# First stage of a metaformer kernel: constants, frame and clearing stores issued in pieces between the groups' transfers

### What does this kernel compute?

```python
x = x + conv_ref(_ln_c(x), w_off, b_off, w_dcn, b_dcn, gamma, beta)
# in conv_ref:
om = _conv3x3(x, w_off, b_off)                      # 27 channels
offset = jnp.concatenate([om[:, :9], om[:, 9:18]], axis=1)
mask = jax.nn.sigmoid(om[:, 18:27])
# bilinear samples of x at the offset places (zero outside the image), times mask,
# multiplied by w_dcn, batch norm, relu
t = to_tokens(x)
t = t + moe(_ln_t(t), router_w, w1, b1, w2, b2)     # 8 experts, top 2
```

### Which lines change?

The identity is loaded first and has a semaphore of its own; the offset weights, their bias and the fold matrix have another. The clearing of the offset weights' tile is signalled apart and comes earlier on VectorE. The other 14 constants are issued two at a time behind the transfers of groups 1 to 7, the frame stores behind those of groups 8 and 9, one clearing store of the spare rows behind each group from 10 on. The loop of SyncE is unrolled. Each engine waits only for what it uses next.

```diff
-        CONSTS = 19
+        CONSTS = 14
...
+                sp.dma_start(ident[:], ident_in).then_inc(ident_loaded, 16)
                 load(0, 0)
                 load(1, 1)
-                for dst, src in ((ident[:], ident_in), (fold[:], fold_in), (gy[:], grid_y), (gx[:], grid_x),
-                                 (iota[:], iota_in), (before[:], before_in), (rowat[:], first_in), (sums[:], sums_in),
-                                 (block_end[:], block_end_in), (token_at[:], token_in), (row_at[:], row_in), (wdcn[:], w_dcn),
-                                 (rws[:], router), (bdcn[:], b_dcn), (gam[:], gamma), (bet[:], beta)):
-                    sp.dma_start(dst, src).then_inc(consts_in, 16)
-
-                sp.wait_ge(zeroed, 1)
+                sp.wait_ge(woff_zeroed, 1)
                 for h in range(HALVES):
                     sp.dma_start(woff[:, h, :, :, 0:OFFS].rearrange("p a b j -> p (a b) j"),
-                                 w_off[:, h]).then_inc(consts_in, 16)
-                sp.dma_start(boff[0:OFFS, :], b_off).then_inc(consts_in, 16)
-
-                for b in range(B):
+                                 w_off[:, h]).then_inc(woff_loaded, 16)
+                sp.dma_start(boff[0:OFFS, :], b_off).then_inc(woff_loaded, 16)
+                sp.dma_start(fold[:], fold_in).then_inc(woff_loaded, 16)
+
+                def load_consts(i):
+
+                    for dst, src in ((before[:], before_in), (gy[:], grid_y), (gx[:], grid_x), (iota[:], iota_in),
+                                     (rowat[:], first_in), (sums[:], sums_in), (block_end[:], block_end_in),
+                                     (token_at[:], token_in), (row_at[:], row_in), (rws[:], router), (bdcn[:], b_dcn),
+                                     (gam[:], gamma), (bet[:], beta), (wdcn[:], w_dcn))[2 * i:2 * i + 2]:
+                        sp.dma_start(dst, src).then_inc(consts_in, 16)
+
+                def zero_frame(b):
                     r0 = b * ENT_Y
                     sp.dma_start(pairs[r0, 1:1 + W, 0:C], zeros[0:W, 0:C]).then_inc(frame_out, 16)
                     sp.dma_start(pairs[r0 + H, 1:1 + W, C:], zeros[0:W, 0:C]).then_inc(frame_out, 16)
                     for col in (0, W + 1):
                         sp.dma_start(pairs[r0:r0 + ENT_Y, col, :], zeros[0:ENT_Y, :]).then_inc(frame_out, 16)
 
-                for n in range(0, spare.shape[0], P):
+                def zero_spare(i):
+                    n = i * P
                     left = min(P, spare.shape[0] - n)
                     sp.dma_start(spare[n:n + left], zeros[0:left, :]).then_inc(frame_out, 16)
...
-                with sp.Fori(0, GROUPS // 2 - 1) as q:
-                    for s in range(2):
-                        store_patches(2 * q + s, s)
-                        sp.wait_ge(x_transposed, 2 * q + s + 1)
-                        load(2 * q + s + 2, s)
-                for s in range(2):
-                    store_patches(GROUPS - 2 + s, s)
+                for i in range(GROUPS):
+                    store_patches(i, i % 2)
+                    if i + 2 < GROUPS:
+                        sp.wait_ge(x_transposed, i + 1)
+                        load(i + 2, i % 2)
+                    if i == 0:
+                        sp.wait_ge(zeroed, 1)
+                    if 1 <= i <= CONSTS // 2:
+                        load_consts(i - 1)
+                    if i in (8, 9):
+                        zero_frame(i - 8)
+                    if 10 <= i < 10 + -(-spare.shape[0] // P):
+                        zero_spare(i - 10)
...
# scalar
-                act.wait_ge(consts_in, 16 * CONSTS)
-                act.wait_ge(zeroed, 1)
                 deviation(0)
+                act.wait_ge(zeroed, 1)
                 for i in range(ZLAG):
                     deviation(i + 1)
                     pad(i)
+                act.wait_ge(woff_loaded, 16 * (HALVES + 2))
...
+                act.wait_ge(consts_in, 16 * CONSTS)
                 act.wait_ge(places_done, 1)
...
# vector
-                nc.vector.memset(zeros[:], 0.0)
...
-                nc.vector.memset(woff[:], 0.0)
                 nc.vector.memset(boff[:], 0.0)
+                nc.vector.memset(woff[:], 0.0).then_inc(woff_zeroed, 1)
+                nc.vector.memset(zeros[:], 0.0)
...
-                dve.wait_ge(consts_in, 16 * CONSTS)
-                nc.vector.tensor_copy(before16[:], before[:])
...
+                    if i == IMG_GROUPS:
+                        dve.wait_ge(consts_in, 16 * CONSTS)
+                        nc.vector.tensor_copy(before16[:], before[:])
...
# tensor
-                pe.wait_ge(consts_in, 16 * CONSTS)
+                pe.wait_ge(ident_loaded, 16)
...
                 for i in range(2 * ZLAG):
+                    if i == ZLAG:
+                        pe.wait_ge(woff_loaded, 16 * (HALVES + 2))
                     image_step(i, i % 2)
...
+                pe.wait_ge(consts_in, 16 * CONSTS)
```

More of the change, by code:

```diff
@@ L275, in build_metaformer @@
         f_ps = [banks[:, 2 * s:2 * s + 2, :] for s in range(2)]
+        ident_loaded = sem("ident_loaded")
+        woff_zeroed = sem("woff_zeroed")
+        woff_loaded = sem("woff_loaded")
         consts_in = sem("consts_in")
@@ L593, in masks @@
                     nc.scalar.activation(mask[:, tiles], om[:, tiles, 2 * TAPS:], ACT.Sigmoid).then_inc(masks_done, 1)
+                deviation(0)
                 act.wait_ge(zeroed, 1)
-                deviation(0)
                 for i in range(ZLAG):
```

### What did one profiled run look like?

The page is one execution under the profiler, slowest core; times in us unless marked ns, Lnnn a source line. Parts: engine busy times, 40 slices in busy tenths (PEclk is TensorE's granted clock), DMA queues, the critical chain, the costliest instruction groups (busy, mean ns, idle before and its releaser), DMA issues.

```text
span 3177.2 us, 50725 instructions
## 1 busy us (share of the span) xinstructions
PE 2776.4 (87%) x14480; PEld 2142.8 (67%) x14480; DVE 2616.1 (82%) x8220; ACT 1639.0 (52%) x3241; POOL 1828.8 (58%) x1908
## 2 busy tenths in 40 slices
PE   1999878899999999999999999974999999999955
PEld 1666556666666766666766676653788888887844
DVE  2667579999999999999999999987788888875655
ACT  0344355555555555555655555555555555542234
POOL 0000067776677777777777777734677777775400
PEclk9999989999999999999999999986999999999976
DMA  5666489999999999999999999974677777777689
GB/s 160 176 178 174 129 344 409 386 409 410 407 403 407 402 403 400 408 404 401 405 402 401 406 405 403 403 278 158 215 241 245 242 236 238 242 230 223 213 354 371
DMA packets 355854, 1010.24 MB, mean 318 GB/s; under 512 B 57004, under 2 KB 79276, under 8 KB 355468
## 3 DMA queue, kind: packets, MB, share of 16 engines
q0 software_dynamic: 215808, 759.59, 60.7%
q1 hardware_dynamic: 139788, 247.66, 25.5%
HBM read 859.65 MB, written 147.42 MB: 317 GB/s over the span
## 4 chain that ended last, share of the span: by engine, by line
DMA 32%; PE 24%; DVE 18%; issue 9%; POOL 9%; ACT 5%; SPq 2%; POOLq 0%; ACTq 0%; DVEq 0%
DMA patch<-patch_table,index 27%; DVE banks L868 9%; PE banks L1195 6%; PE banks L1314 6%; PE banks L1326 5%; DVE blend L868 5%; POOL patch L522 4%; POOL results L540 4%; DMA out_y<-res 3%; ACT banks L622 2%; PE banks L1285 2%; PE banks L1303 1%; POOL patch_table L532 1%; ACT zsh L577 1%; PE banks L1278 1%
## 5 line engine op out<-in xcount | busy, mean ns | idle before, releaser
L522 POOL DMA_INDIRECT patch<-patch_table,index x1296 | 1226.2, 946 | 881.1 <-DVE bnmv L880 405.3
L1249 PE MATMUL banks<-samp,wdcn 128*128 128x256 f32 x5184 | 1227.9, 380 | 0.0
L868 DVE SCALAR_TENSOR_TENSOR banks<-patch,weight,banks 128x256 f32<-128x256 f32 x2592 | 1114.6, 482 | 82.7 <-ACT banks L622 44.2
L1249 PEld LDWEIGHTS banks<-samp,wdcn 128*128 128x128 f32 x5184 | 936.0, 191 | 100.8
L622 ACT ACTIVATE banks<-patch,weight 128x256 f32<-128x256 f32 x1296 | 618.5, 478 | 677.9 <-DMA patch<-patch_table,index 491.5
L1236 PE MATMUL banks<-ident,blend 128*128 128x128 f32 x2592 | 479.7, 294 | 133.2 <-DVE blend L868 102.7
L868 DVE SCALAR_TENSOR_TENSOR blend<-patch,weight,banks 128x256 f32<-128x256 f32 x1296 | 560.3, 473 | 0.0
L1236 PEld LDWEIGHTS banks<-ident,blend 128*128 128x128 f32 x2592 | 262.9, 141 | 440.1 <-issue 335.8
L540 POOL DMA_INDIRECT results<-yrow,dest_i x320 | 325.6, 1018 | 158.7 <-issue 85.0
L629 ACT ACTIVATE samp<-banks 128x512 f32<-128x512 f32 x648 | 375.3, 579 | 39.9 <-PE banks L1249 39.5
L532 POOL DMA_INDIRECT patch_table<-tok,to_row x288 | 276.8, 961 | 158.8 <-issue 84.4
(11 more groups left out here) (162 smaller groups left out, 2365.9 us busy)
## 6 DMA issues: line engine op xcount, KB each, us to landing
xrow<-patch_table SPq DMA_DIRECT2D x160, 258.0 KB
ygot<-results SPq DMA_DIRECT2D x72, 512.0 KB, 7.1
w2b<-in_experts SPq DMA_DIRECT2D x80, 384.0 KB, 3.7
patch_table<-xn SPq DMA_DIRECT2D x48, 576.0 KB, 3.4
patch<-patch_table,index POOLq DMA_INDIRECT x1296, 9.0
w1s<-in_experts SPq DMA_DIRECT2D x80, 256.0 KB
xin<-in_x SPq DMA_DIRECT2D x48, 384.0 KB, 3.9
xx<-in_x SPq DMA_DIRECT2D x36, 512.0 KB, 5.9
```

What stands on the lines that cost most here:

```text
L522: pool.indirect_dma_start(patch[:, n % SLOTS, :], None, table[0:ENTRIES], bass.IndirectOffsetOnAxis(ap=index[:, tile, k:k + 1], axis=0),). ...
L868: ins = nc.vector.scalar_tensor_tensor(blend[:, t % 2, j] if c == CORNERS - 1 else acc, patch[:, n % SLOTS, c * C:(c + 1) * C], weight[:, ...
L1249: last = nc.tensor.matmul(cv_ps[g % 2][:, m], wdcn[:, h, k, m * P:(m + 1) * P], samp[:, t % 2, h], start=(k == 0 and h == 0 and m == 0), s ...
```

### How long did it take before?

| | |
|---|---|
| time, median of 3 runs | 3175.26 us (3174.59 to 3181.05) |
| profiled execution | 3179.03 us, span 3177.2 us |
| TensorE busy | 2776.4 us (87%) |
| VectorE busy | 2616.1 us (82%) |
| ScalarE busy | 1639.0 us (52%) |
| GpSimd busy | 1828.8 us (58%) |
| mean granted TensorE clock | 0.967 |
| TensorE busy, 40 to 60 us | 0.00 us |
| TensorE busy, 160 to 200 us | 38.31 us |
| DMA share and rate, 160 to 200 us | 0.62, 177 GB/s |
| first gather of the second stage | near 406 us |

### Did it help?

The kernel now needs 0.69% less time.

| | before | after |
|---|---|---|
| time, median (4 runs each) | 3176.25 us (3174.59 to 3181.05) | 3154.36 us (3152.60 to 3158.67) |
| ratio, 95% interval | | 0.9931 [0.9913, 0.9948] |
| profiled execution, span | 3179.03, 3177.2 us | 3153.29, 3151.5 us |
| TensorE's first work | 18.62 us | 5.57 us |
| third group's transposes | 66.10 us | 18.47 us |

The kernel became 21.9 us faster. The offset matmuls begin 47.3 us sooner, but the first gather comes only 22.9 us sooner: more than half of the gain is lost again inside the first stage.

A forecast was written before the change was run, and what follows sets the result against it. TensorE sets the first stage's pace once the offset matmuls run, and everything behind waits for that stage to end. 3175 us minus 46 saved at the start plus 15 of stall gives 3144 us, range 3124 to 3160.

The forecast's parts named there:

- The start: First stage: third group's transposes near 20 us instead of 66.10, offset matmuls near 35 us instead of 81.17, saving 46 us.
- The reading that one DMA engine of sixteen takes all rows of a column store: Frame's four column stores, 97 rows each: one engine takes all their rows, at 25 GB/s, a sixteenth of the bandwidth.
- The stall: First stage, group transfers queue behind the moved column stores and weights' load: 32 us, partly hidden, estimated to cost 15 us.
- The columns: Four column stores of 194 KB, moved behind groups 8 and 9: some 25 us in sum on one DMA engine.
- The 6.6 us taken as hidden by the two buffers: First stage: of the 32 us of moved transfers, two buffers hide about one period, 6.6 us.
- the 10 us of free queue: First stage: three groups leave some 10 us of free queue to absorb part of the 32 us.
- The load of the 2304 KB of weights ahead of the columns: Convolution weights' load, right before the moved column stores: about 7 us at 350 GB/s, counted in the 32 us.
- The way to the other side: SyncE's queue blocked by slow stores; stalls reach 46 us or more, ending near 3178 us; within 0.2% 0.05, slower 0.02.

### Why was the prediction right, and where its terms were off?

The forecast was 3144 us, in a range of 3124 to 3160. The kernel became 21.9 us faster (3176.25 to 3154.36 us), inside the range and 10 us above its middle. The main cause of the gain is the order in SyncE's queue. Before, the third group's load stood behind the constants, the frame and the clearing stores, and TensorE waited 38.1 us for it; with them moved behind the groups, the offset matmuls begin at 33.84 instead of 81.17 us. Of these 47.3 us, 27.2 are lost again, most of them because four stores of 97 rows, the left and right columns of the frame in both images, each run on a single DMA engine and now stand in the way of the groups' transfers: with these stores cut into 96 rows and 1 row, nothing else changed, the changed kernel took 3133.5 us instead of 3154.4. The same stores had made most of the wait before: with only this cut in the kernel before, the 38.1 us were 11.5.

- **The start: offset matmuls near 35 us, a saving of 46 us.** Right: 33.84 us, 47.3 us sooner. The way there was as forecast too: first work at 5.57 us (5.5 forecast), third group at 18.47 (20), and 15.4 us from there to the offset matmuls (15.1).
- **What brings it.** The prediction gave the gain to the whole change. The split waits alone, with the old order of the transfers, took 3177.0 us against 3176.5 before, ratio 1.0001 [0.9991, 1.0011]: TensorE started at 5.18 us and waited 54.4 us for the third load. The new order is what counts; without the split waits it could have brought less, which was not tried.
- **The reading that one DMA engine of sixteen takes all rows of a column store, 97 being prime.** Borne out by two runs. With 96 rows and 1 row the changed kernel gained another 20.9 us, and the kernel before alone gained 26.4 us (3149.5 us), more than the whole change. The page "DMA: Bandwidth & Descriptors" of the Trainium skill, section "Why a DMA increments its semaphore by 16 and not by 1", says that a transfer is spread over the largest number of engines up to 16 that divides the sizes of the slowest dimension on both sides, so 97 rows get one and 96 rows get sixteen. This case agrees: 25 GB/s and a DMA share of 0.07, about one sixteenth, while a 97-row store ran alone, and no such stretch after the cut. Only 97 and 96 rows were tried here, so that divisors decide is not shown by these runs.
- **The stall, estimated at 15 us.** This step missed: the groups lost 27.2 us between 61 and 122 us, of which the waits for loads alone were 20.8. Two terms were too small. The columns were taken as 25 us, read from slices of the time in which the rate was 25 GB/s; four times 194 KB at 25 to 26 GB/s is about 31 us (an estimate), and with the frame stores moved behind the last group the second stage waited for them until 367.6 us, after an issue at 333.3 us. And the clock was left out: behind the three waits TensorE was granted 0.54 of its clock (75 to 80 us), then 0.50 (90 to 95 and 110 to 115 us), where 0.50 is the 1.2 GHz level and 1.0 is 2.4 GHz. Three groups ran at it, wholly or in part, which adds 4.7 us in the offset matmuls and about 1.2 us ahead of them. Adding these 6 and 6 us to the 15 gives 27 us, but that is a sum after the fact, and it still holds the 7 us of the weights, which their own run did not bear out. The 6.6 us taken as hidden by the two buffers and the 10 us of free queue were not tested by themselves; how they split stays open.
- **The load of the 2304 KB of weights ahead of the columns, taken as 7 us.** Not borne out as a term of its own. With the load moved from group 7 to group 28 the kernel took 3157.5 us instead of 3154.4, and the two waits behind the columns alone summed to 21.3 us, as the three before (20.8 us). The weights' own price shows only with the columns out of the way: one wait of 3.17 us with the columns cut, or 3.43 us with the frame stores behind the last group, and one group at the slow clock.
- **The way to the other side: the issue is blocked, and the stalls add up to the 46 us or more.** Half of it happened: the store issued behind the columns took 8.50 and 7.51 us to issue instead of 0.36. The clearing stores of the spare rows behind the later groups cost next to nothing: from 121.82 us on, one group came every 6.6 us, but for one of 7.4 us, which took 7.9 before. With the frame stores in ScalarE's own queue the time was 3147.1 us: TensorE's waits for loads fell from 20.8 to 9.5 us, and ScalarE stood for 14.8 us instead.
- **The rest of the sum.** A start 47.3 us sooner and 27.2 us lost leave 20.1 us; the first gather came 22.9 us sooner. Of the 2.8 us between, 1.7 is one offset group near the end of the stage that ran at the slow clock before (5.86 us) and not after (4.16 us). Another 1.0 us are groups between 250 and 370 us that came 0.3, 1.2 and 0.3 us late before, against one that came 0.8 us late after. So the time lies inside the range although the stall was 12 us larger than forecast: the range left 16 us above its middle.

### What carries over to other kernels?

Look at the row count of every transfer, not only its bytes: a store of 194 KB in 97 rows ran at 25 GB/s, which makes some 8 us (an estimate), and cutting off one row of each of the four was worth more (26.4 us) than moving all stores and constants behind the groups (21.9 us); both together took the kernel to 3133.5 us. Moving slow transfers off the start pays only as far as the new place has free queue time: look there for the store or load that will stand behind them, and count the clock that TensorE loses with each long wait. And before waits are split, find what the next transfer stands behind, since TensorE's earlier start alone brought nothing.

### What did the runs show of the hardware?

- A transfer that runs on one engine can hold the engine that issues others behind it: SyncE's next issues took 8.50 and 7.51 us instead of 0.36, and ScalarE, when it issued the same stores, did no work for 14.76 us.
- A second queue let the groups' loads pass the columns, but not at full pace: with the columns in ScalarE's queue, TensorE's waits for loads fell from 20.8 to 9.5 us, while a load still took 8.5 us (median) from issue to landing, against 8.6 us with one queue and 4.1 us where no column ran.
- The clock fell while TensorE stood: granted 1.00 from 88 to 89 us and 0.50 from 90 to 95 us, after TensorE had stood from about 86 us on, and the offset matmuls that followed took 6.15 us instead of 4.18. The page "TensorE: Matmul & The Clock Gate" of the Trainium skill, section "Part 1: The HAM clock gate", names 1.2 and 2.4 GHz as the only two levels, with the lower one after idling; the durations here, 1.94 against 1.04 us for the same eight transposes, agree. In the first 38 us the clock's column reads 1.00 although the eight transposes at 18.47 us take 1.94 us; there the durations tell the level and the column does not.
